# Attention projections and values as three fp32r products, each chunk whole in every other step

## What was changed

Projection weights, value weights and normalized inputs are split into a high part (12 bits, fp32r) and the rest, and each fp32 product becomes three fp32r products: high by high, high by rest, rest by high. The weights are combined and split in the first expert layer (before: combined in the preparation), stored to DRAM, and loaded when a layer's kind changes. `misc` now issues a whole chunk of values, outputs or projections in every second step and nothing in the step between. Outputs stay fp32. Normalization of a batch begins three steps earlier; `proj` lives in `lo`, and four chunks of it are held instead of two.

```diff
+        w_dram = nc.dram_tensor("w_dram", [2, 2, P, KC, 3, C], F32).ap()
# first expert layer, VectorE, behind the blocks and ahead of the loop that adds the results
+                    if load:
+                        combine_causal(dve, wcomb)
+                        dve.drain().then_inc(combined, 1)
+                        dve.wait_ge(whi_ready, 1)
+                        dve.tensor_tensor(wraw[:, 0, :, 0:2, :], wcomb, whi[:, 0, :, 0:2, :], ALU.subtract)
+                        dve.tensor_tensor(wraw[:, 0, :, 2, :], wraw[:, 0, :, 2, :], whi[:, 0, :, 2, :], ALU.subtract)
+                        dve.tensor_tensor(wraw[:, 1, :, :, :], wraw[:, 1, :, :, :], whi[:, 1, :, :, :],
+                                          ALU.subtract).then_inc(wlo_ready, 1)
# first expert layer, SyncE, at its end
+                        sp.wait_ge(wlo_ready, 1)
+                        for kind in range(2):
+                            sp.dma_start(w_dram[kind, 0], whi[:, kind, :, :, :]).then_inc(w_stored, 16)
+                            sp.dma_start(w_dram[kind, 1], wraw[:, kind, :, :, :]).then_inc(w_stored, 16)
+                        sp.wait_ge(w_stored, 64)
# attention
-            STEPS_ALL = range(-29, STEPS * NB + 26)
+            STEPS_ALL = range(-32, STEPS * NB + 26)
# attention, GpSimd
+                        for k in range(KC):
+                            b = batch_at(step, -27 + k)
+                            if b is not None:
+                                if k == 0:
+                                    pool.wait_ge(xh_ready, b + 1)
+                                pool.tensor_tensor(xl[:, b % 2, k, :], xt[:, k, :], xh[:, b % 2, k, :].bitcast(F32),
+                                                   ALU.subtract).then_inc(xl_ready, 1)
# attention, ScalarE
-                        b = batch_at(step, -25)
+                        b = batch_at(step, -28)
...
-                            act.activation(xnT2[:, b % 2, :, :], pb[:, bank:bank + 2, :], ACT.Copy).then_inc(xnT_ready, 1)
+                            act.activation(xt, pb[:, bank:bank + 2, :], ACT.Copy).then_inc(xt_ready, 1)
+                            act.wait_ge(xt_ready, b + 1)
+                            act.activation(xh[:, b % 2, :, :], xt, ACT.Copy).then_inc(xh_ready, 1)
# attention, TensorE, misc: values (part == 0 alone; before, one t in each part)
-                            t = 2 * half + part
-                            for k in range(KC):
-                                last = pe.matmul(pb[:, 7, part * C:(part + 1) * C], xnT2[:, b % 2, k, t * P:(t + 1) * P],
-                                                 w[:, k, 2, :], start=(k == 0), stop=(k == KC - 1))
+                            for at in range(2):
+                                t = 2 * half + at
+                                for k in range(KC):
+                                    for n, (x, w) in enumerate(((xh, 0), (xh, 1), (xl, 0))):
+                                        last = pe.matmul(pb[:, 7, at * C:(at + 1) * C], x[:, b % 2, k, t * P:(t + 1) * P],
+                                                         wv[:, w, k, :], start=(k + n == 0), stop=(k == KC - 1 and n == 2))
# outputs: both t of a pair in part 0
+                            for at in range(2):
+                                t = 2 * pair + at
...
# projections: both k in part 0
-                            last = pe.matmul(pb[:, 7, :], w[:, k, is_k, c * P:(c + 1) * P], xnT2[:, b % 2, k, :],
-                                             start=(k == 0), stop=(k == KC - 1))
+                            for k in range(KC):
+                                for n, (w, x) in enumerate(((0, xh), (0, xl), (1, xh))):
+                                    last = pe.matmul(pb[:, 7, :], wqk[:, w, k, is_k, c * P:(c + 1) * P], x[:, b % 2, k, :],
+                                                     start=(k + n == 0), stop=(k == KC - 1 and n == 2))
```

More of the change, by code:

```diff
@@ new lines, in combine_causal, with columns, head_vec @@
+        def combine_causal(dve, dst_all):
+            s_std, s_rec = colscale[:, 0:H], colscale[:, H:2 * H]
+            use, keep = usev[:, 0:H], usev[:, H:2 * H]
+            dve.tensor_scalar(use, use, 0.1, None, ALU.is_gt)
+            dve.drain()
+            dve.tensor_scalar(keep, use, -1.0, 1.0, ALU.mult, ALU.add)
+            dve.drain()
+            t0 = tail[:, 0:64].rearrange("p (a d j) -> p a d j", a=2, d=8)
+            t1 = tail[:, 64:128].rearrange("p (a d j) -> p a d j", a=2, d=8)
+            def columns(w):
+                return w.rearrange("p (a d j) -> p a d j", a=2, d=HD)
+            for k in range(KC):
+                for c in range(KC):
+                    def head_vec(v, par):
+                        return v[:, c * 8:(c + 1) * 8].rearrange("p (j a) -> p a j", a=2)[:, par, :]\
+                            .unsqueeze(1).broadcast_to([P, 8, 4])
+                    q = columns(wraw[:, 0, k, 0, c * P:(c + 1) * P])
+                    kk = columns(wraw[:, 0, k, 1, c * P:(c + 1) * P])
+                    for n, (own, other) in enumerate(((q, kk), (kk, q))):
+                        dst = columns(dst_all[:, k, n, c * P:(c + 1) * P])
+                        for a in range(2):
+                            dve.tensor_tensor(dst[:, a, 0:8, :], own[:, a, 0:8, :], head_vec(s_std, a), ALU.mult)
+                            dve.tensor_tensor(t0[:, a], own[:, a, 8:16, :], head_vec(keep, a), ALU.mult)
+                            dve.tensor_tensor(t1[:, a], other[:, a, 8:16, :], head_vec(use, a), ALU.mult)
+                        dve.drain()
+                        dve.tensor_tensor(tail[:, 0:64], tail[:, 0:64], tail[:, 64:128], ALU.add)
+                        dve.drain()
+                        for a in range(2):
+                            dve.tensor_tensor(dst[:, a, 8:16, :], t0[:, a], head_vec(s_rec, a), ALU.mult)
+                        dve.drain()
@@ L953, in attention @@
                     keys.append(("max",) + max_at(step))
-                if batch_at(step, -25) is not None:
-                    keys.append(("turn_x", batch_at(step, -25)))
+                if batch_at(step, -28) is not None:
+                    keys.append(("turn_x", batch_at(step, -28)))
                 for key in keys:
@@ L1092, in stack, with weights, value_weights @@
                                           .then_inc(stacked[c], 16)
-                    for step in STEPS_ALL:
+                    def weights(first_batch):
+                        kind = 0 if causal(first_batch) else 1
+                        for part in range(2):
+                            sp.dma_start(wqk[:, part, :, :, :].bitcast(F32),
+                                         w_dram[kind, part, :, :, 0:2, :]).then_inc(wqk_loaded, 16)
+                    def value_weights(first_batch):
+                        kind = 0 if causal(first_batch) else 1
+                        for part in range(2):
+                            sp.dma_start(wv[:, part, :, :].bitcast(F32),
+                                         w_dram[kind, part, :, :, 2, :]).then_inc(wv_loaded, 16)
+                    weights(0)
+                    value_weights(0)
+                    for step in STEPS_ALL:
+                        b = batch_at(step, -16)
+                        if b is not None and b % NBATCH == NBATCH - 1 and b + 1 < NB:
+                            sp.wait_ge(p_psum, 2 * KC * (b + 1))
+                            weights(b + 1)
+                        b = batch_at(step, 5)
+                        if b is not None and b % NBATCH == NBATCH - 1 and b + 1 < NB:
+                            sp.wait_ge(v_psum, 2 * (b + 1))
+                            value_weights(b + 1)
                         b, g = max_at(step - 1)
@@ L1235, in misc @@
                         b, half, part = value_at(step)
-                        if b is not None:
-                            if part == 0 and half == 0:
+                        if b is not None and part == 0:
+                            if half == 0:
                                 pe.wait_ge(proj_ready, 2 * KC * min(b + 2, NB))
@@ L1241, in misc @@
                                     pe.wait_ge(x_added, 2 * (b - 1))
-                            if part == 0 and half == 1:
+                                if b % NBATCH == 0:
+                                    pe.wait_ge(wv_loaded, 32 * (b // NBATCH + 1))
+                            else:
                                 pe.wait_ge(v_ready, 2 * b + 1)
-                            w = wcau if causal(b) else wfull
-                            t = 2 * half + part
-                            for k in range(KC):
-                                last = pe.matmul(pb[:, 7, part * C:(part + 1) * C], xnT2[:, b % 2, k, t * P:(t + 1) * P],
-                                                 w[:, k, 2, :], start=(k == 0), stop=(k == KC - 1))
@@ L1251, in misc @@
+                            last.then_inc(v_psum, 1)
                         b, pair, part = out_at(step)
```

(48 more changed lines are left out.)

81 lines of the change are left out of this document (40 added, 41 removed).

## The computation

```python
x = x + 0.5 * _L0_ffn_ref(_layernorm(x), ...)     # experts
x = x + _L0_attn_ref(_layernorm(x), ...)          # decay attention
x = x + 0.5 * _L0_ffn_ref(_layernorm(x), ...)
x = x + 0.5 * _L1_ffn_ref(_layernorm(x), ...)     # causal attention
x = x + _L1_attn_ref(_layernorm(x), ...)          # full attention
x = x + 0.5 * _L1_ffn_ref(_layernorm(x), ...)
# each attention layer:
q, k, v = x @ wq + bq, x @ wk + bk, x @ wv + bv
out = (softmax(q @ k.T / 4) @ v) @ wo + bo
```

## Where the time went without the edit

| what | before |
|---|---|
| time, median of 3 runs | 2044.51 us (2041.5 to 2048.58) |
| profiled execution, its own time | 2040.02 us |
| its span in the profile | 2038.3 us, granted TensorE clock 0.911 |
| PE busy over the span | 1652.3 us (81%) |
| DVE / ACT / POOL busy | 1448.2 / 892.6 / 793.5 us |
| causal, 1000 to 1100 us: PE / DVE / ACT busy | 92.70 / 81.00 / 57.47 us |
| full, 1300 to 1600 us: PE / DVE / ACT busy | 295.64 / 242.02 / 211.45 us |
| combining the causal weights, 0 to 60 us, DVE | 13.2 us (lines 241 to 248) |

### Its profile

One profiled execution on the slowest core, in us unless ns is written; L12 is line 12 of the kernel. 1 busy time (PEld: TensorE's weight loads), 2 busy tenths in 40 slices (PEclk: granted clock), 3 DMA queues, 4 the chain that ended last, 5 costly groups with the idle time before them and its releaser, 6 DMA issues.

```text
span 2038.3 us, 30912 instructions
## 1 busy us (share of the span) xinstructions
PE 1652.3 (81%) x9606; PEld 832.9 (41%) x9607; DVE 1448.2 (71%) x4569; ACT 892.6 (44%) x1388; POOL 793.5 (39%) x1223
## 2 busy tenths in 40 slices
PE   2528249997383369999999999999999999999997
PEld 2418225556283134444444433333333344444443
DVE  5585446765854257788887888878887778888875
ACT  0102012211020135555555577776777755555544
POOL 3426521114365424444445522222222244444433
PEclk9999669995597578899999999999999999999979
DMA  6505300002053274344444444334334344444420
GB/s 230 174 20 148 102 20 0 0 0 73 26 151 95 51 87 64 55 59 64 64 64 64 64 64 61 51 49 64 59 53 63 50 63 74 75 74 75 75 44 22
DMA packets 95572, 137.21 MB, mean 67 GB/s; under 512 B 19243, under 2 KB 52792, under 8 KB 94400
## 3 DMA queue, kind: packets, MB, share of 16 engines
q1 hardware_dynamic: 84384, 115.14, 32.1%
q0 software_dynamic: 7680, 16.80, 3.1%
q10 hardware_dynamic: 3360, 3.48, 0.5%
HBM read 37.29 MB, written 25.17 MB: 31 GB/s over the span
## 4 chain that ended last, share of the span: by engine, by line
PE 43%; DVE 11%; ACT 4%; issue 4%; DVEq 2%; POOL 1%; SPq 1%; DMA 0%; POOLq 0%
PE pb L1326 10%; PE pb L1214 9%; PE pb L1281 8%; PE pb L1230 6%; PE pb L1262 4%; PE pb L1247 3%; ACT probs L1134 3%; DVE pb L1364 3%; DVE before_max L1360 2%; DVEq L1371 1%; DVE row_max L1373 1%; DVE stats L1414 1%; DVE x_sb L1408 1%; DVE o_t L1398 1%; PE pb L1295 1%
## 5 line engine op out<-in xcount | busy, mean ns | idle before, releaser
L1134 ACT ACTIVATE probs<-pb 128x1024 f32<-128x1024 f32 (+3 forms) x768 | 619.4, 809 | 400.3 <-PE pb L1214 397.9
L1024 POOL TENSOR_SCALAR_AFFINE_SELECT probs<-probs 128x256 f32<-128x256 f32 x512 | 208.0, 407 | 420.5 <-ACT probs L1134 413.7
L1360 DVE TENSOR_REDUCE before_max<-pb 128x2 f32<-128x256 f32 (+2 forms) x384 | 262.2, 683 | 150.6 <-PE pb L1230 150.4
L1357 DVE TENSOR_REDUCE row_max<-pb 128x2 f32<-128x1024 f32 x256 | 310.6, 1216 | 78.4 <-PE pb L1230 75.8
L1214 PE MATMUL pb<-qst,kst 50*128 50x512 f32 (+3 forms) x1536 | 345.7, 448 | 14.6 <-DMA qst<-shift 7.8
L1326 PE MATMUL pb<-probs,v_aug 128*32 128x512 f32 (+3 forms) x3072 | 337.9, 513 | 0.8 <-POOL probs L1024 0.5
L1214 PEld LDWEIGHTS pb<-qst,kst 50*128 50x128 f32 x1536 | 146.7, 188 | 467.2 <-issue 356.4
L1364 DVE CUSTOM_DVE_ANT_0 pb<-pb,mask_ts 128x128 f32<-128x128 f32 x1024 | 272.9, 309 | 32.1 <-PE pb L1230 32.0
L1230 PE MATMUL pb<-kst,qst 48*128 48x512 f32 (+3 forms) x1536 | 281.1, 364 | 7.3 <-ACT probs L1134 2.8
L1051 POOL TENSOR_TENSOR lo<-proj,hi 128x512 fp32r<-128x512 f32 x96 | 122.0, 1271 | 144.0 <-ACT hi L1164 137.2
L1230 PEld LDWEIGHTS pb<-kst,qst 48*128 48x128 f32 x1536 | 150.6, 193 | 30.9 <-ACT probs L1134 22.1
(11 more groups left out here) (182 smaller groups left out, 2235.0 us busy)
## 6 DMA issues: line engine op xcount, KB each, us to landing
qst<-hi SPq DMA_DIRECT2D x192, 128.0 KB, 4.2
kst<-hi SPq DMA_DIRECT2D x192, 128.0 KB, 4.5
slots_dram<-work SPq DMA_DIRECT2D x96, 128.0 KB, 2.0
qst<-lo SPq DMA_DIRECT2D x96, 128.0 KB, 5.1
kst<-lo SPq DMA_DIRECT2D x96, 128.0 KB, 5.1
work<-in_ffn_masks SPq DMA_DIRECT2D x8, 1024.0 KB, 5.6
xn_dram<-work SPq DMA_DIRECT2D x16, 512.0 KB, 3.9
qst<-shift SPq DMA_DIRECT2D x384, 4.0 KB
```

The lines of the kernel that those rows point to most:

```text
L1024: pool.affine_select(out=diagonal, in_=diagonal, compare_op=ALU.is_ge, fill=0.0, base=0, pattern=[[0, 2], [1, P]], channel_multiplier=-1). ...
L1134: act.activation(probs[:, u % TPB, 2 * n:2 * n + 2, 0:width], pb[:, bank:bank + 2, 0:width], ACT.Exp, scale=HD ** -0.5).then_inc(unit_exp, 1)
L1357: last = dve.tensor_reduce(row_max[:, g, :, r % 8], pb[:, bank:bank + 2, :], AX_X, ALU.max)
L1360: dve.tensor_reduce(before_max[:, g, :, r % 8], pb[:, bank:bank + 2, 0:t * P], AX_X, ALU.max)
```

## Forecast, written ahead of the run

TensorE was taken to set the pace in the attention layers (98.5% busy full, 93% causal). Terms 6 + 0 + 13 + 3 = 22 us longer, taken as 12, gave 2056 us, range 1995 to 2095.

## On the chip

The edit cost 5.3% of the run time.

The changed kernel takes 2150.56 us (median of 4 runs, 2147.48 to 2157.14) against 2043.01 us for the kernel before; the ratio is 1.0533, 95% interval 1.0495 to 1.0572. It is slower by about 107 us, where 12 us were forecast.

A forecast was written before the change was run, and what follows sets the result against it.

The forecast's parts named there:

- The empty step: Full layer, every second step, left without a chunk: its second row product waits 0.6 us for an exponential, 4.8 us a batch.
- the ring: Attention steps: the second row product takes the first score product's banks, so it waits until the exponential has read them.
- The price of the full layer: Full layer: 4.0 us less TensorE work against 4.8 us of waits, a loss of 0.8 us a batch, 6 us.
- The causal layers: Causal layers: score products wait for VectorE's two longest rows, 4 us a batch, eating up the gain: 0.
- The line that it quoted for such a wait: Last batches of the kernel before, steps carrying no product: the second row product waits 0.55 us for the exponential.
- added waits that replace others: Causal steps: about half of the added waits may replace waits already there, so 22 us longer was taken as 12.
- Ahead of attention: First expert layer: combining, splitting and stores add 18 us, lighter preparation returns perhaps 5; attention starts 3 us later.
- The strongest way to the other side: Causal layers absorb the waits in 7% idle TensorE time, gaining 54 us, ending near 2012 us; faster had 0.36.

## Afterwards

### Why the prediction had the direction right and the size wrong

The forecast was 12 us slower, 2056 us in a range of 1995 to 2095; measured were 107 us slower, 2150.56 us. The layers are told below from the profiled executions, which lie 117 us apart.

**The main cause.** The change takes work from TensorE and gives it waits, and the waits cost more. In the full layer, with the granted clock at 1.00 before and after, TensorE's busy time fell by 446.9 - 427.2 = 20 us and its idle time rose from 7 to 55 us: 28 us longer. In the causal layers, 79 us longer, idle time rose by 68 us, from 69.5 to 137.5, and the granted clock came down: 230 us at 1.2 GHz, 84 before. So busy time rose by 11 us there instead of falling; at the full layer's rate, 2.5 us a batch, it would have fallen by 39, which leaves about 50 us for slower products: 68 - 39 + 50 = 79. This split is an estimate.

Two other figures bear on what the clock costs. Two neighbouring batches of a variant with half a chunk in each step, which hold the same work, took 51.7 us at full clock and 61.6 us with 27 us at 1.2 GHz, 0.37 us for each, which makes 54 us of the 146 us more at that level. Between the longest and the shortest of the changed kernel's own four executions 45 us more at the lower clock went with only 9.6 us more time, 0.21 for each, which makes 31 us. That the lower clock costs time here, and that it comes of the waits, is shown by products of a matrix of zeros put into the waits of the causal layers: TensorE had more to do, the clock came back to 0.96 and 0.95, and the kernel took 2129.36 us, 21 us less. At that clock the causal layers still took 46 us more than before; how much of this is waits and how much the zero products themselves was not separated.

**The empty step: right.** The prediction read from the order of the ring that the second row product of a step without a chunk waits 0.6 us for an exponential; it waits 0.65. (Its own figures, 0.50 + 1.02 - 1.0, give 0.52.) With whole chunks in every other step alone, fp32 products kept, the full layer took 483.8 us, as in the changed kernel (482.5; 454.2 before); with the new products and half a chunk a step it took 446.2.

**The price of the full layer: mis-sized.** The prediction set 4.0 us of saved products a batch against 4.8 us of waits and got 0.8 us, 6 in all. Measured were 2.5 us less busy time and 6.0 us more idle time a batch: 3.5, 28 in all. A product of 512 columns was estimated at 0.235 us from a row of sixteen products of 256 columns, and inside a chunk that came out: 0.23 to 0.24 us from one to the next. The first and the last of a chunk take some 0.1 us more each, and this was left out: a projection takes 1.58 us, not 1.41, a value chunk 1.62 us, not 1.49. The waits were short by the transposition of each batch, which now stands where it waits 0.7 us for an exponential, and by the second copy of the inputs that the split adds on ScalarE: it takes 1.06 us and runs ahead of an exponential, for which a row product then waited 1.21 us.

**The causal layers: the step that failed.** The prediction gave them 0 us: 4.0 us a batch of saved products, 64 us in all, against 64 us of waits of score products for VectorE's long rows. They got 79 us longer. The amount of waiting was near (68 us more idle time), but the wait named was not the one that grew: score products waited 8.8 us for VectorE's row maxima, while row products waited 51.8 us for exponentials (2.7 before), a wait that the prediction set aside there because the exponentials are shorter. What failed outright is the saving: TensorE's busy time rose by 11 us in place of falling by 64. The prediction counted products and waits at full clock only. The line that it quoted for such a wait, from the last batches of the kernel before, showed more: the row product behind the wait of 0.55 us took 0.80 us there, and a like one takes 0.50 at full clock. The sum priced the wait and not what waits do to the products after them. It also took 10 us off for added waits that replace others and called this half of them; half of 64 us would be 32. Some did go: TensorE's transpositions of row maxima waited 4.1 us for VectorE in place of 23.6.

**Left out altogether.** Normalization three steps earlier was given no price inside the layers. Done alone in the kernel before, it added 43 us (2083.63 us against 2040.17): the transposition waits for exponentials (15.7 us in all), it no longer covers the time in which the first projection waits for VectorE (20.4 us, where it was 5.0), and the causal clock falls from 0.95 to 0.92. In the causal layers, with the same products as before, TensorE was busy 26 us longer and idle 9 us longer.

**Ahead of attention: somewhat less than forecast.** Forecast were 13 us for the first expert layer and 3 us for the start of attention. The first transposition behind the expert layer started at 286.11 us in place of 279.30, 6.8 us later, and the first exponential of attention 9.9 us later.

**The strongest way to the other side** had the causal layers absorb the waits in TensorE's 7% of idle time, for a gain of 54 us. That idle time was not free room: with more waits in it the clock came down. Even the variant with half a chunk of the new products in every step, which has no empty steps, took 913 us in the causal layers, against 839 before.

The page "TensorE: Matmul & The Clock Gate" of the Trainium skill, section "A second HAM failure mode: psum-queue depth-cycling", says that short idle times between groups of matmuls, in a kernel that cycles through PSUM banks, make the clock swing between its two levels. The trace agrees: in a stretch of the second causal layer the waits ahead of the lower clock were 1.35, 1.38 and 1.75 us long, and the trace's record of the clock has 44 separate stretches at the lower level in the 16 causal batches, 11 before.

Open stays how much of the 79 us belongs to each part of the change. Alone, whole chunks in every other step cost the causal layers 39 us and the early normalization 36; the new products with half a chunk in every step, early normalization included, cost 74, and the change 79. The parts do not add up; that they share the clock is a likely reason, not shown. The new products with the old time of normalization were not tried, since the split must be done before the projection starts, so what the split's own copies, subtractions and weight loads cost the causal layers is not known.

### What to carry to other kernels

Where several engines pass work through a small ring, work between two products of a chain is also the time in which the other engines catch up; price what its absence exposes before counting what its removal saves. And when TensorE gets less to do in a stage that it does not limit alone, look at the granted clock of the stretches that already have less: the last 138 us of the kernel before, where steps run out of chunks, had 0.90, against 0.98 to 1.00 in the 1000 us ahead of them. In the layer that ran at full clock throughout, the same chunks cost 36 us more whole in every other step than as halves in each.

### What was not expected of the hardware

The same 335 products of a causal batch took 51.7 us or 61.6 us in one execution, at a granted clock of 1.00 and 0.78 and with TensorE idle for about as long (6.4 and 5.3 us). Products with zeros that change nothing made a kernel faster: 2121.8 to 2085.26 us with halves, 2150.56 to 2129.36 us with whole chunks. In one stretch of 19 us of the changed kernel's second causal layer no single wait was longer than 1.75 us, and the clock still fell, twice. A short run of products costs more each than a long one: half a projection, three products of 512 columns, takes 0.91 us in its step, and six take 1.58, since the first and the last take about 0.1 us more than the 0.23 to 0.24 us of those between.
